# Node sums of edge features: one-hot as weights in four 32-column strips, features streamed, sums transposed on TensorE

## The chip, the core and the metric

The kernel runs on one NeuronCore of a Trainium2 chip. The metric is the device time of one execution in microseconds (us).

## What is computed

Two graph layers on 3125 nodes with 128 features and 53125 edges, whose targets `dst` are sorted. The change touches `agg` of the second layer only, the sum of the edge features over the edges of each target node.

```python
def layer0(x, edge_row, edge_col, edge_vals, weight):
    msgs = x[edge_col] * edge_vals[:, None]
    return segment_sum(msgs, edge_row, n) @ weight
def layer1(x, edge_attr, u, W1, b1, ..., edge_dst):
    agg = segment_sum(edge_attr, edge_dst, n)
    h = concatenate([x, agg, u_exp], axis=1)
    h = layer_norm(relu(h @ W1 + b1), g1, be1)
    h = layer_norm(relu(h @ W2 + b2), g2, be2)
    return h @ W3 + b3
x = layernorm(x + layer0(x, src, dst, edge_weight, L0_weight))
x = layernorm(x + layer1(x, edge_attr_128, u, W1, b1, ...))
```

## The kernel before, in words

The nodes are cut into 25 tiles of W = 125. For each tile a window of 2304 consecutive edges is read, P = 128 partitions by J = 18 edges each, that holds all its edges. The program has two stages. The edge stage goes over the 25 windows; the dense stage goes over the 25 tiles and builds the adjacency blocks of layer 0 (L959), multiplies them with x (L972), and runs the matrices and norms of both layers, pipelined over the tiles.

In window g of the edge stage, the engines do this, each in its own order of instructions, with counting semaphores between them:

- VectorE: own_count (L687), the one-hot of the next window (L663), the rank (L696), the values (L701), the running count of the next window (L670), `at_rank` (L708), and 7 of the 18 slices of `at_node` (L711). `at_node[p][e, j, n]` is 1 where edge (e, j) has node n of the tile as its target.
- ScalarE (`keep`): the other 11 slices of `at_node` (distances L462, relu L467), then for the window before (`keep_sums`) two copies of the records (L479, L484) and the copy of the feature sums from PSUM to `agg1` (L488).
- TensorE (`window_step`): the count products of the next window (`count_ranks`, L893 and L894), 18 float16 products into `rec_ps` (L908), and 18 float32 products into `agg1_ps` (L917). After that group comes the semaphore `agg1_mm`, for which ScalarE's copy, VectorE's and ScalarE's next writing of `at_node`, and SP's loading of features four windows on wait.
- SP loads the features of a window (L386) into a ring of four buffers; POOL loads parts of the index columns (L289).

The 18 products of L917 are the ones that the change rewrites. Their weights are the features, 128 edges by 128 features, and the one-hot is streamed, 125 nodes, so that the sums stand with the features on the partitions, which is how the dense stage wants them (`agg1_own`):

```python
MM(agg1_ps[p][:, 0:W], attr[k][:, j * D:(j + 1) * D], at_node[p][:, j, :],
   start=(j == 0), stop=(j == J - 1))
```

The index columns are prepared in three parts: windows 0, 1 to 6, and 7 to 24. At windows 0 and 6 (`new_part`) VectorE prepares the next part before it counts, and TensorE does the count products of the next window behind L917 and not ahead of L908. After window 24 TensorE makes the products of the bias row (L926 to L928, 3 columns of weights) and of the flag (L930). ScalarE copies the row, POOL splits it in a chain (L345 to L359), and the dense stage takes it.

Of the kernel before, what the change touches and what calls it, by code (L numbers as in the profile page):

```python
# [23 lines left out]
ALU = mybir.AluOpType  # L24
ACT = mybir.ActivationFunctionType
AX = mybir.AxisListType

P = 128
N_NODES = 3125
N_EDGES = 53125  # L30
D = 128
D_U = 16
W = 125
TILES = N_NODES // W
J = 18
# [12 lines left out]
PAIR = 2  # L48
# [5 lines left out]
STAGES = 4  # L54
ROUND = 12582912.0
EPS = 1e-5
SPLIT = 3
N_ROW_STEPS = 3 * SPLIT - 1 + 2
FJ = ROW // TILES
# [4 lines left out]
def wait_count(engine, semaphore, count):  # L64

    if isinstance(count, int) and count <= 0:
        return
    engine.wait_ge(semaphore, count)
# [5 lines left out]
def gnn(nc, x, src, dst, edge_attr, edge_weight, w0, u, w1, b1, g1, be1, w2, b2, g2, be2, w3, b3, out):  # L74
    with ExitStack() as ctx:
        def sb(name, shape, dt=F32):
            return ctx.enter_context(nc.sbuf_tensor(name, shape, dt))
# [19 lines left out]
        ident, ident16 = sb("ident", [P, P]), sb("ident16", [P, P], F16)  # L97
# [28 lines left out]
        start = sb("start", [1, TILES], I32)  # L126
# [17 lines left out]
        def carve(parts, shape, dt=F32):  # L144
# [14 lines left out]
        attr = [carve(P, [J * D]) for _ in range(RING)]  # L159
        at_rank = [carve(P, [J // 2, P * 2], F16).rearrange("p h (r c) -> p h r c", c=2) for _ in range(PAIR)]  # L160
        values = [carve(P, [J, B * FIELDS], F16) for _ in range(PAIR)]
        at_node = [carve(P, [J, W]) for _ in range(PAIR)]
# [25 lines left out]
        records = sb("records", [P, TILES, FIELDS, SLOTS, 2], F16)  # L188
        agg1 = sb("agg1", [D, TILES, W])
# [5 lines left out]
        cover = sb("cover", [P, 2])  # L195
        covered = sb("covered", [P, len(PART_ENDS)])
        flag_f = sb("flag_f", [1, 2])
        flag = sb("flag", [1, 1], I32)


        x_own = [sb(f"x_own{i}", [W, D]) for i in range(PAIR)]
        agg1_own = sb("agg1_own", [D, W])
        agg0_t = sb("agg0_t", [D, W])

# [8 lines left out]
        banks = [bank(f"bank{i}") for i in range(8)]  # L213
        base_ps, rec_ps, agg1_ps, start_ps, flag_ps = banks[0:2], banks[2:4], banks[4:6], banks[6], banks[7]
# [7 lines left out]

        names = """iota number rank_no ones before ident zeroed eps dst_in sampled below below_n start_sum start_f start bucket_end node_no
            x_in weights_in u_rep ones_bf row_mm row row_steps setup checked in_set count base own_count rank at_rank values at_node lo1_now distance at_node_act
            rec_mm agg1_mm records agg1 cover cover_sum flag_f flag
            tgt1h src1h weighted adj_mm adj agg_mm agg0 x_own agg1_own
            layer_mm relu sums stats mean_var std rstd offset normed result turn_mm turned kept
            gen_turn gen_zeroed gen_in gen_x gen_dve gen_mm gen_step gen_done step""".split()
        s = {n: sem(f"s_{n}") for n in names}
# [14 lines left out]
        def cols(t, g):  # L244

            return t[:, bass.ds(g, 1), :].rearrange("p a j -> p (a j)")
# [12 lines left out]
        def edge_windows(engine, step):  # L259

            for g in range(FIRST):
                step(g, g % RING)
            with engine.Fori(0, (TILES - FIRST) // RING) as turn:
                for k in range(FIRST, FIRST + RING):
                    step(turn * RING + k, k % RING)
# [31 lines left out]
        def _(pool):  # L297
# [12 lines left out]
                           channel_multiplier=0, allow_small_or_imprecise_dtypes=True).then_inc(s["iota"], 1)  # L310
# [6 lines left out]
                                    pattern=[[1, P]], channel_multiplier=-1).then_inc(s["before"], 1)  # L317
            nc.gpsimd.memset(ident16[:], 0.0).then_inc(s["ident"], 1)
            pool.wait_ge(s["ident"], 1)
            nc.gpsimd.affine_select(out=ident16[:], in_=ident16[:], compare_op=ALU.not_equal, fill=1.0, base=0,  # L320
                                    pattern=[[-1, P]], channel_multiplier=1).then_inc(s["ident"], 1)
            pool.wait_ge(s["start"], 1)
            for part in (1, 2):
                low, high = part_of(part)
# [1 line left out]
                load_columns(pool, [weights, targets], high - ON_POOL[part], high, s_window_in_pool[part])  # L326
            nc.gpsimd.iota(node_no[:], pattern=[[1, P]], base=0, channel_multiplier=0,
                           allow_small_or_imprecise_dtypes=True).then_inc(s["node_no"], 1)
            nc.gpsimd.memset(ident[:], 0.0).then_inc(s["ident"], 1)
            pool.wait_ge(s["ident"], 3)  # L330
            nc.gpsimd.affine_select(out=ident[:], in_=ident[:], compare_op=ALU.not_equal, fill=1.0, base=0,
                                    pattern=[[-1, P]], channel_multiplier=1).then_inc(s["ident"], 1)
            nc.gpsimd.memset(extra0[:], 0.0).then_inc(s["zeroed"], 1)
            nc.gpsimd.memset(eps[:], EPS).then_inc(s["eps"], 1)
            nc.gpsimd.memset(ones_bf[:], 1.0).then_inc(s["ones_bf"], 1)
# [110 lines left out]
        def _(act):  # L446
# [7 lines left out]
            def keep(g, k):  # L454
                p = k % PAIR

                wait_count(act, s["distance"], g - PAIR + 1)
                nc.scalar.activation(lo1_now[p][:], cols(dst_lo1, g), ACT.Copy).then_inc(s["lo1_now"], 1)
                act.wait_ge(s["lo1_now"], g + 1)
                wait_count(act, s["at_node_act"], g)  # L460
                for j in range(ON_ACT):
                    i = nc.scalar.activation(distance[:, j, :], node_no_f, ACT.Abs, scale=-1.0,  # L462
                                             bias=lo1_now[p][:, j:j + 1])
                i.then_inc(s["distance"], 1)
                act.wait_ge(s["distance"], g + 1)
                wait_count(act, s["agg1_mm"], g - PAIR + 1)
                nc.scalar.activation(at_node[p][:, 0:ON_ACT, :], distance[:], ACT.Relu, scale=-1.0,  # L467
                                     bias=ones[:, 0:1]).then_inc(s["at_node_act"], 1)
                if not (isinstance(g, int) and g == 0):
                    keep_sums(g - 1, 1 - p)  # L470
                if isinstance(g, int) and g + 1 in PART_ENDS:

                    act.wait_ge(s["setup"], n_setup * (PART_ENDS.index(g + 1) + 2))

            def keep_sums(g, p):
                act.wait_ge(s["rec_mm"], g + 1)
                by_bucket = rec_ps[p][:, 0:FIELDS * B].rearrange("p (b f) -> p b f", f=FIELDS)

                nc.scalar.activation(  # L479
                    records[:, 0:TILES, :, bass.ds(g, 1), :].rearrange("p t f a c -> p t f (a c)"),  # L480
                    by_bucket[:, 0:TILES, :].unsqueeze(3).to_broadcast([P, TILES, FIELDS, 2]), ACT.Copy) \
                    .then_inc(s["records"], 1)

                nc.scalar.activation(  # L484
                    records[:, bass.ds(g, 1), :, TILES:SLOTS, :].rearrange("p a f s c -> p (a f) (s c)"),
                    by_bucket[:, TILES:B, :].rearrange("p c f -> p f c").to_broadcast([P, FIELDS, 2]), ACT.Copy).then_inc(s["records"], 1)
                act.wait_ge(s["agg1_mm"], g + 1)
                nc.scalar.activation(cols(agg1, g), agg1_ps[p][:, 0:W], ACT.Copy).then_inc(s["agg1"], 1)  # L488

            act.wait_ge(s["setup"], n_setup)  # L490
            edge_windows(act, keep)
            keep_sums(TILES - 1, (TILES - 1) % PAIR)
            act.wait_ge(s["row_mm"], 1)
            nc.scalar.activation(row[:], row_ps, ACT.Copy).then_inc(s["row"], 1)

# [384 lines left out]
        def _(pe):  # L880
            MM = nc.tensor.matmul
# [6 lines left out]
            def count_ranks(g, p):  # L888

                pe.wait_ge(s["count"], g + 1)  # L890
                wait_count(pe, s["own_count"], g - PAIR + 1)
                to = base_ps[p][:, 0:B * J].rearrange("p (b j) -> p b j", j=J)
                MM(to, before[:], count[p][:, :, J - 1:J].to_broadcast([P, B, J]), start=True, stop=False)  # L893
                MM(to, ident16[:], count[p][:], start=False, stop=True).then_inc(s["base"], 1)  # L894

            count_ranks(0, 0)

            def window_step(g, k):
                p = k % PAIR
                new_part = isinstance(g, int) and g + 1 in PART_ENDS  # L900
                if not new_part:
                    count_ranks(g + 1, 1 - p)

                pe.wait_ge(s["at_rank"], g + 1)
                pe.wait_ge(s["values"], g + 1)
                wait_count(pe, s["records"], 2 * (g - PAIR + 1))
                for j in range(J):
                    i = MM(rec_ps[p][:, 0:FIELDS * B], at_rank[p][:, j // 2, :, j % 2], values[p][:, j, :],  # L908
                           start=(j == 0), stop=(j == J - 1))
                i.then_inc(s["rec_mm"], 1)  # L910

                pe.wait_ge(s["at_node"], g + 1)
                pe.wait_ge(s["at_node_act"], g + 1)
                pe.wait_ge(s_attr_in[k], 16 * (g // RING + 1) if isinstance(g, int) else 16 + 4 * (g - k))
                wait_count(pe, s["agg1"], g - PAIR + 1)
                for j in range(J):
                    i = MM(agg1_ps[p][:, 0:W], attr[k][:, j * D:(j + 1) * D], at_node[p][:, j, :],  # L917
                           start=(j == 0), stop=(j == J - 1))
                i.then_inc(s["agg1_mm"], 1)
                if new_part:  # L920
                    count_ranks(g + 1, 1 - p)

            edge_windows(pe, window_step)
            pe.wait_ge(s["weights_in"], 16 * n_weights)
            pe.wait_ge(s["u_rep"], 2)
            MM(row_ps[:, 0:D], u_rep[:], w1u_sb[:], start=True, stop=True)  # L926
# [138 lines left out]
```

## Time and profile before

| what | us |
|---|---|
| median of 3 runs (lowest, highest) | 488.52 (488.48, 488.98) |
| the profiled execution | 489.86 |
| its span, first to last instruction | 488.2 |
| TensorE / VectorE / ScalarE busy | 423.6 / 425.6 / 316.3 |

The profile shows one execution. The span is what the instructions cover, the execution's time also has what lies around it. Engines are named PE (TensorE matmul), PEld (its weight loads), DVE (VectorE), ACT (ScalarE) and POOL. Times within the trace count from the span's start. A matmul's duration contains its way through the array, so it is longer than the step from one start to the next.

### The profile page before, as it was taken

Reading aid. Unit: us, or ns where it says so; the run is one execution under the profiler, and the core shown is the slowest. Engines: PE = TensorE matmul, PEld = TensorE weight load, DVE = VectorE, ACT = ScalarE, POOL = GpSimd, SP = SyncE. Lnnn points to the kernel's source line nnn. Section 1 sums busy time; section 2 is a strip of 40 time slices with the busy share of each in tenths; the row PEclk is TensorE's granted clock in tenths of the full one; section 3 lists DMA queues with packets and bytes.
Section 4 is the critical chain, followed back from the end, with each engine's and each line's share of the span. In section 5 each row is a group of like instructions: output and inputs, shape, how many; then the busy total and the mean of one; then the engine's idle time right before and its main releaser. Section 6 shows DMA issues by size and latency. Waiting matters only on the chain.

```text
span 488.2 us, 13030 instructions
## 1 busy us (share of the span) xinstructions
PE 423.6 (87%) x4388; PEld 399.2 (82%) x4388; DVE 425.6 (87%) x703; ACT 316.3 (65%) x852; POOL 55.8 (11%) x77
## 2 busy tenths in 40 slices
PE   0639874988888998799999999999999999999943
PEld 0529773887877888799999999999999999999931
DVE  4699999999999999999898998999899899989233
ACT  2285838688888884356666666766666676666631
POOL 5445500000000000891000000000000000000000
PEclk9969995999999999899999999999999999999975
DMA  3466636754555520000000000000000000000000
GB/s 119 116 205 204 215 112 205 278 189 172 187 187 188 189 97 0 1 1 2 2 9 5 5 7 8 5 5 5 5 5 7 9 5 5 5 5 5 13 5 16
DMA packets 17709, 34.25 MB, mean 70 GB/s; under 512 B 6795, under 2 KB 14485, under 8 KB 14485
## 3 DMA queue, kind: packets, MB, share of 16 engines
q1 hardware_dynamic: 15940, 33.53, 20.0%
q0 software_dynamic: 1312, 0.38, 0.7%
q8 instruction: 13, 0.21, 0.2%
q10 hardware_dynamic: 432, 0.03, 0.1%
q14 instruction: 12, 0.09, 0.1%
HBM read 32.33 MB, written 1.60 MB: 70 GB/s over the span
## 4 chain that ended last, share of the span: by engine, by line
PE 56%; DVE 25%; issue 9%; POOL 5%; DMA 2%; POOLq 1%; DVEq 1%; ACT 1%
PE bank L972 29%; PE bank L959 13%; DVE count L670 5%; DVE arena L708 4%; DVE arena L711 4%; DVE rank_all L696 4%; PE bank L917 3%; PE bank L1016 3%; DVE own_count L687 2%; POOL row_own L353 2%; PE bank L981 2%; PE bank L993 1%; PE bank L1014 1%; PE bank L1013 1%; PE bank L1011 1%
## 5 line engine op out<-in xcount | busy, mean ns | idle before, releaser
L972 PE MATMUL bank<-arena,x_sb 125*128 125x125 f32 x1250 | 160.4, 279 | 0.0
L972 PEld LDWEIGHTS bank<-arena,x_sb 125*128 125x128 f32 x1250 | 147.2, 192 | 2.7
L514 ACT ACTIVATE arena<-bank 125x500 f32<-125x500 f32 (+1 forms) x175 | 96.4, 559 | 78.9 <-PE bank L972 39.6
L917 PE MATMUL bank<-arena 128*128 128x125 f32 x900 | 111.2, 284 | 0.7
L917 PEld LDWEIGHTS bank<-arena 128*128 128x128 f32 x900 | 107.1, 199 | 2.6 <-issue 1.7
L743 DVE TENSOR_TENSOR arena<-arena,records 128x3328 f16<-128x3328 f16 x50 | 95.2, 1905 | 0.0
L959 PE MATMUL bank<-arena 128*128 128x125 f16 x1300 | 85.1, 220 | 3.1 <-DVE arena L743 3.1
L462 ACT ACTIVATE arena<-number,lo_now 128x125 f32<-128x125 f32 x275 | 82.4, 386 | 0.8
L959 PEld LDWEIGHTS bank<-arena 128*128 128x128 f16 x1300 | 79.6, 99 | 3.8 <-issue 3.2
L738 DVE TENSOR_TENSOR arena<-records,node_no 128x3328 f16<-128x3328 f16 x25 | 48.3, 1932 | 1.1 <-issue 0.2
L734 DVE TENSOR_TENSOR arena<-records,node_no 128x3328 f16<-128x3328 f16 x25 | 47.5, 1901 | 0.0
L908 PEld LDWEIGHTS bank<-arena 128*128 128x128 f16 x450 | 23.5, 103 | 28.4 <-issue 16.9
L908 PE MATMUL bank<-arena 128*128 128x104 f16 x450 | 27.1, 219 | 16.9 <-DVE arena L708 16.9
L467 ACT ACTIVATE arena<-arena,ones 128x1375 f32<-128x1375 f32 x25 | 36.1, 1443 | 0.8
L708 DVE TENSOR_TENSOR arena<-rank_all,rank_no 128x2304 f16<-128x2304 f16 x25 | 33.4, 1338 | 0.0
L565 ACT ACTIVATE normed<-to_norm,offset,rstd 125x128 f32<-125x128 f32 x69 | 29.2, 484 | 1.7 <-DVE offset L860 1.7
L670 DVE TENSOR_TENSOR_SCAN count<-scan_mask,in_set 128x468 f16<-128x468 f16 x26 | 29.3, 1128 | 0.1
L893 PE MATMUL bank<-count,before 128*128 128x468 f16 x26 | 10.2, 393 | 21.7 <-DVE count L670 21.7
L701 DVE TENSOR_TENSOR arena<-in_set,field 128x1872 f16<-128x1872 f16 x25 | 28.2, 1127 | 0.0
L820 DVE SCALAR_TENSOR_TENSOR agg_t<-bank,extra 128x125 f32<-128x125 f32 x25 | 7.2, 289 | 23.3 <-PE bank L972 23.3
L711 DVE TENSOR_TENSOR arena<-number,dst_lo 128x875 f32<-128x875 f32 x25 | 26.6, 1064 | 0.0
L696 DVE TENSOR_REDUCE rank_all<-own_count 128x468 f16 (+1 forms) x25 | 24.8, 992 | 0.1
(119 smaller groups left out, 440.8 us busy)
## 6 DMA issues: line engine op xcount, KB each, us to landing
arena<-in_edge_attr SPq DMA_DIRECT2D x25, 1152.0 KB, 5.2
x_sb<-in_x SPq DMA_DIRECT2D x1, 1562.5 KB
out<-result SPq DMA_DIRECT2D x25, 62.5 KB
win_src<-in_src SPq DMA_DIRECT2D x24, 9.0 KB, 2.9
win_w<-in_edge_weight POOLq DMA_DIRECT2D x24, 9.0 KB, 2.5
win_dst<-in_dst POOLq DMA_DIRECT2D x17, 9.0 KB, 3.4
dst_all<-in_dst SPq DMA_DIRECT2D x1, 207.5 KB
w_sb<-in_L_gnn_W SPq DMA_DIRECT2D x2, 64.0 KB
```

The costliest lines, as they stand in the source:

```text
L462: i = nc.scalar.activation(distance[:, j, :], node_no_f, ACT.Abs, scale=-1.0, bias=lo1_now[p][:, j:j + 1])
L514: nc.scalar.activation(adj[k][:, 0:n], adj_ps[k][0:W, 0:n], ACT.Copy).then_inc(s["adj"], 1)
L670: nc.vector.tensor_tensor_scan(count[p][:].rearrange("p b j -> p (b j)"), scan_mask[:].rearrange("p b j -> p (b j)"), in_set[p][:, :, 0], ...
L708: TT(at_rank[p], rank.rearrange("p (h c) -> p h c", c=2).unsqueeze(2).to_broadcast(halves), rank_no[:].unsqueeze(1).to_broadcast(halves), ...
L711: TT(at_node[p][:, ON_ACT:J, :], node_no_f.unsqueeze(1).to_broadcast([P, J - ON_ACT, W]), cols(dst_lo1, g)[:, ON_ACT:J].unsqueeze(2).to_br ...
L734: TT(by_pairs(tgt1h[p]), from_records(b, 1), every_node, ALU.is_equal).then_inc(s["tgt1h"], 1)
L738: TT(by_pairs(src1h), from_records(b, 0), every_node, ALU.is_equal).then_inc(s["src1h"], 1)
L743: TT(by_pairs(weighted[p][k]), by_pairs(src1h), from_records(b, 2 + k), ALU.mult).then_inc(s["weighted"], 1)
L908: i = MM(rec_ps[p][:, 0:FIELDS * B], at_rank[p][:, j // 2, :, j % 2], values[p][:, j, :], start=(j == 0), stop=(j == J - 1))
L917: i = MM(agg1_ps[p][:, 0:W], attr[k][:, j * D:(j + 1) * D], at_node[p][:, j, :], start=(j == 0), stop=(j == J - 1))
L959: i = MM(adj_ps[k][:, c * W:(c + 1) * W], tgt1h[p][:, slot, :], weighted[p][part][:, slot, 0:W], start=(part == 0), stop=(part == PARTS - 1))
L972: i = MM(agg0_ps[p][:, 0:W], rows, adj[ORDER[p][q]][:, c * W:(c + 1) * W], start=(slot == 0), stop=(slot == SLOTS - 1))
```

## The change

In the edge stage the operands of the float32 products trade places. The one-hot is now the weights, in four strips of the nodes (32, 32, 32 and 29 columns), each of which writes its own 32 partitions of the PSUM bank, and the 128 features are streamed for each strip. The sums come out with the nodes on the partitions. ScalarE copies them to `agg1_rows`; TensorE turns them over with a transpose (`turn_rows`) into bank 6 or 7, one window later; ScalarE copies the turned sums to `agg1` (`keep_turned`). The float32 identity is made ahead of POOL's loads, since the edge stage now needs it. After window 24, TensorE turns the last window and waits for the last copy before the row products.

```diff
+QUAD = 32
+QUADS = -(-W // QUAD)
...
+        agg1_rows = [sb(f"agg1_rows{i}", [W, D]) for i in range(PAIR)]
...
@@ POOL: ahead of the wait for s["start"] and of its loads
+            nc.gpsimd.memset(ident[:], 0.0).then_inc(s["ident"], 1)
+            pool.wait_ge(s["ident"], 3)
+            nc.gpsimd.affine_select(out=ident[:], in_=ident[:], compare_op=ALU.not_equal, fill=1.0, base=0,
+                                    pattern=[[-1, P]], channel_multiplier=1).then_inc(s["ident"], 1)
...
@@ ScalarE
                 if not (isinstance(g, int) and g == 0):
                     keep_sums(g - 1, 1 - p)
+                if not (isinstance(g, int) and g <= 1):
+                    keep_turned(g - 2, p)
...
                 act.wait_ge(s["agg1_mm"], g + 1)
-                nc.scalar.activation(cols(agg1, g), agg1_ps[p][:, 0:W], ACT.Copy).then_inc(s["agg1"], 1)
+                wait_count(act, s["rows_turned"], g - PAIR + 1)
+                nc.scalar.activation(agg1_rows[p][:], agg1_ps[p][0:W, 0:D], ACT.Copy).then_inc(s["agg1_rows"], 1)
+
+            def keep_turned(g, p):
+                act.wait_ge(s["rows_turned"], g + 1)
+                nc.scalar.activation(cols(agg1, g), banks[6 + p][:, 0:W], ACT.Copy).then_inc(s["agg1"], 1)
...
             keep_sums(TILES - 1, (TILES - 1) % PAIR)
+            keep_turned(TILES - 2, (TILES - 2) % PAIR)
+            keep_turned(TILES - 1, (TILES - 1) % PAIR)
...
@@ TensorE
+            pe.wait_ge(s["ident"], 4)
+
+            def turn_rows(g, p):
+
+                pe.wait_ge(s["agg1_rows"], g + 1)
+                wait_count(pe, s["agg1"], g - PAIR + 1)
+                nc.tensor.transpose(banks[6 + p][:, 0:W], agg1_rows[p][:], ident[0:W, 0:W]).then_inc(s["rows_turned"], 1)
...
-                wait_count(pe, s["agg1"], g - PAIR + 1)
+                wait_count(pe, s["agg1_rows"], g - PAIR + 1)
                 for j in range(J):
-                    i = MM(agg1_ps[p][:, 0:W], attr[k][:, j * D:(j + 1) * D], at_node[p][:, j, :],
-                           start=(j == 0), stop=(j == J - 1))
+                    for q in range(QUADS):
+                        nodes = slice(q * QUAD, min((q + 1) * QUAD, W))
+                        i = MM(agg1_ps[p][nodes, 0:D], at_node[p][:, j, nodes], attr[k][:, j * D:(j + 1) * D],
+                               start=(j == 0), stop=(j == J - 1))
                 i.then_inc(s["agg1_mm"], 1)
+                if not (isinstance(g, int) and g == 0):
+                    turn_rows(g - 1, 1 - p)
...
             edge_windows(pe, window_step)
+            turn_rows(TILES - 1, (TILES - 1) % PAIR)
+            pe.wait_ge(s["agg1"], TILES)
```

TensorE in the edge stage, a window's end and the next window's start, before (L893, L894 the count products, L908 the records, L917 the feature sums):

```order
L917 MATMUL bank<-arena 128x125 x18
L893 MATMUL bank<-count,before 128x468
L894 MATMUL bank<-count,ident 128x468
L908 MATMUL bank<-arena 128x104 x18
L917 MATMUL bank<-arena 128x125 x18
```

and with the change, where L938 are the strips, L915 the transpose, and L905, L906 and L927 the same products as L893, L894 and L908:

```order
L938 MATMUL bank<-arena 32x128 x3
L938 MATMUL bank<-arena 29x128
L915 MATMUL bank<-ident,agg_rows 128x125
L905 MATMUL bank<-count,before 128x468
L906 MATMUL bank<-count,ident 128x468
L927 MATMUL bank<-arena 128x104 x18
L938 MATMUL bank<-arena 32x128 x3
L938 MATMUL bank<-arena 29x128
```

The two rows of L938 come 18 times in a window; a transpose of the window before stands between the group and the next count products.

ScalarE in the loop of the edge stage, before, one window:

```order
L462 ACTIVATE arena<-number,lo_now 128x125 x11
L467 ACTIVATE arena<-arena,ones 128x1375
L479 ISA
L479 ACTIVATE records<-bank 128x100x2
L484 ISA
L484 ACTIVATE records<-bank 128x4x2
L488 ISA
L488 ACTIVATE agg<-bank 128x125
```

and with the change (L465 and L470 make `at_node`, L484 and L489 are the copies of the records):

```order
L465 ACTIVATE arena<-number,lo_now 128x125 x11
L470 ACTIVATE arena<-arena,ones 128x1375
L484 ISA
L484 ACTIVATE records<-bank 128x100x2
L489 ISA
L489 ACTIVATE records<-bank 128x4x2
L494 ACTIVATE agg_rows<-bank 125x128
L498 ISA
L498 ACTIVATE agg<-bank 128x125
```

The one copy of the sums has become two: L494 of window g-1, and behind it L498 of the turned sums of window g-2.

## Rows read from the trace of the kernel before

**Rows 1.** The page: busy us, share and instructions of each engine.
```profile
PE 423.6 (87%) x4388; PEld 399.2 (82%) x4388; DVE 425.6 (87%) x703; ACT 316.3 (65%) x852; POOL 55.8 (11%) x77
```
**Rows 2.** Stretches: length, busy PE, PEld, DVE, ACT, POOL, granted clock, DMA.
```profile
34.00:41.30 7.30, 7.23 (x54) 7.23 (x55) 7.30 (x9) 2.44 (x6) 3.64 (x7) 0.66 0.51 172
120.00:190.00 70.00, 61.72 (x617) 55.67 (x616) 70.00 (x78) 59.98 (x177) 0.00 (x0) 1.00 0.42 152
```
**Rows 3.** Order of time, PE, 157 to 164 us: start us, us, instruction, idle before.
```profile
157.28 0.36 PE L893 MATMUL bank<-count,before 128*128 128x468 f16 x1
...
159.49 4.28 PE L917 MATMUL bank<-arena 128*128 128x125 f32 x36
163.61 0.36 PE L893 MATMUL bank<-count,before 128*128 128x468 f16 x1
```
**Rows 4.** Order of time, ACT, 151 to 158 us.
```profile
151.81 3.30 ACT L462 ACTIVATE arena<-number,lo_now 128x125 f32<-128x125 f32 x11
...
155.14 1.45 ACT L467 ACTIVATE arena<-arena,ones 128x1375 f32<-128x1375 f32 x1
...
157.57 0.28 ACT L488 ACTIVATE agg<-bank 128x125 f32 x1 [0.70 <-PE bank L917]
```
**Rows 5.** Line L917: duration ns min/median/max, first and last start.
```profile
L917 PEld LDWEIGHTS bank<-arena x900: 186/192/333, 19.2 to 195.2; 128*128 128x128 f32 x180
L917 PE MATMUL bank<-arena x900: 274/275/537, 19.3 to 195.3; 128*128 128x125 f32 x180
```
**Rows 6.** Order of time, PE and PEld, behind the last window.
```profile
195.50 0.38 PE L926 MATMUL bank<-w1u_sb,u_rep 17*3 17x128 f32 x2
...
195.94 0.38 PE L928 MATMUL bank<-b_sb,ones 1*3 1x128 f32 x2
...
196.25 0.30 PEld L930 LDWEIGHTS bank<-cover,ones 128*128 128x128 f32 x2 [0.22 <-issue]
```
**Rows 7.** Order of time, PE, windows 0, 1 and the start of 2.
```profile
19.27 5.51 PE L917 MATMUL bank<-arena 128*128 128x125 f32 x36
...
34.07 1.74 PE L908 MATMUL bank<-arena 128*128 128x104 f16 x18 [0.29 <-DVE arena L708]
35.60 5.86 PE L917 MATMUL bank<-arena 128*128 128x125 f32 x36
41.30 0.36 PE L893 MATMUL bank<-count,before 128*128 128x468 f16 x1
...
41.70 0.99 PE L908 MATMUL bank<-arena 128*128 128x104 f16 x18
42.52 4.25 PE L917 MATMUL bank<-arena 128*128 128x125 f32 x36
```
**Rows 8.** Order of time, PE, window 7.
```profile
81.72 1.74 PE L908 MATMUL bank<-arena 128*128 128x104 f16 x18 [0.29 <-DVE arena L708]
83.26 5.93 PE L917 MATMUL bank<-arena 128*128 128x125 f32 x36
89.02 0.36 PE L893 MATMUL bank<-count,before 128*128 128x468 f16 x1
```
**Rows 9.** Order of time, DVE: own_count of windows 1 and 7, start of the third part.
```profile
28.59 0.63 DVE L687 TENSOR_TENSOR own_count<-bank,in_set 128x468 f16<-128x468 f32 x1
...
65.83 0.32 DVE L613 TENSOR_SCALAR dst_q<-win_dst 128x324 f32<-128x324 int32 x1
...
76.25 0.63 DVE L687 TENSOR_TENSOR own_count<-bank,in_set 128x468 f16<-128x468 f32 x1
```
**Rows 10.** Order of time: a transpose group on PE, the last copy on ACT.
```profile
240.51 0.48 PE L981 MATMUL bank<-ident,normed 125*128 125x125 f32 x3
...
195.61 0.28 ACT L488 ACTIVATE agg<-bank 128x125 f32<-128x125 f32 x1 [3.93 <-PE bank L917]
```
**Rows 11.** Order of time, POOL, ahead of its first load.
```profile
5.79 0.67 POOL L320 TENSOR_SCALAR_AFFINE_SELECT ident<-ident 128x128 f16<-128x128 f16 x1
9.86 0.76 POOL L289 DMA_DIRECT2D win_w<-in_edge_weight  x1 [3.40 <-issue]
```

More of the change, by code:

```diff
@@ L224, in gnn @@
             x_in weights_in u_rep ones_bf row_mm row row_steps setup checked in_set count base own_count rank at_rank values at_node lo1_now distance at_node_act
-            rec_mm agg1_mm records agg1 cover cover_sum flag_f flag
+            rec_mm agg1_mm agg1_rows rows_turned records agg1 cover cover_sum flag_f flag
             tgt1h src1h weighted adj_mm adj agg_mm agg0 x_own agg1_own
@@ L328, in _ @@
                            allow_small_or_imprecise_dtypes=True).then_inc(s["node_no"], 1)
[L329 to L332, printed above, removed]
             nc.gpsimd.memset(extra0[:], 0.0).then_inc(s["zeroed"], 1)
```

## The prediction

> **What bounds the kernel now.** The page first: VectorE 87% busy, TensorE 87%, so the shares decide nothing; the stages do [rows 1]. The table by stretches comes next. In the edge stage, 11 windows between 120 and 190 us, VectorE is busy 70.00 of 70.00 us, TensorE 61.72 and ScalarE 59.98 [rows 2]: VectorE sets the pace there. The order of time on TensorE shows one window: a count product at 157.28, the 36 passes of L917 at 159.49, the next count product at 163.61 [rows 3]. A window lasts 6.33 us, and the group that the change rewrites holds TensorE for 4.12 of them, 0.114 a pass. What TensorE needs when it doesn't wait is seen two windows after the start: counts 0.40 (41.30 to 41.70), L908 0.82 (41.70 to 42.52), L917 4.12, together 5.34 us [rows 3, 7]. So it has 0.99 us to spare in a window. The test for the change is whether the new group takes more than that spare time.
>
> **What a float32 product costs.** 18 products a window are 36 passes: each stands in the trace as two pairs of weight load and matmul (900 records for 450 products) [rows 5]. With 3 columns of weights and 128 streamed, L926 and L928 start 0.44 us apart with four passes between: 0.110 a pass [rows 6]. So streaming 128 float32 columns is what holds TensorE, whatever the weights' width. The two loads of L930, 128 columns each, lie 0.30 - 0.19 = 0.11 apart [rows 6]; a load of 32 columns is then an estimated 0.027.
>
> **The change part by part.**
> (a) The group. Each of the 18 products becomes four, of 32, 32, 32 and 29 weight columns, all streaming 128 features: 72 products, 144 passes instead of 36. One after the other they are 144 x 0.110 = 15.8 us. Strips use different columns of the array, so two of them could stream together. But both passes of a product stand behind one another on the same strip, and the next strip's pair comes only after them; if matmuls start in program order, at most the second pass of one strip runs beside the first of the next. A strip then costs 0.110 + d, where d is the delay from the second pass to the next strip's first. No row shows d. Lower bound 0 (the next strip's load is wholly hidden), upper bound 0.046, the shortest step of a whole pair in this trace (L908) [rows 7]. I take 0.027, the estimated load of 32 columns, as the rows nearest to a strip are those of L930. X, the group's time in a window, is 72 x 0.137 = 9.86 us (7.92 to 11.2).
> The Trainium skill, "TensorE: Matmul & The Clock Gate", Part 3, says that matmuls in different tiles start about 4 ns apart and that they never overtake; by it X would be 72 x 0.114 = 8.2 us and the time 572 (an estimate). No row here shows a strip.
> (b) Fixed costs. A full-width group beside a narrow one costs a gap: from the last pass of L917, at 195.3, to L926 0.20 instead of 0.11, from L928's second pass, at 196.05, to L930 0.20 again [rows 5, 6], so 0.09 each, twice a window. The new transpose L915 is one pass, 0.11 (L981, three in 0.48 with 0.27 for the last) [rows 10]. TensorE's window: 0.40 + 0.82 + 0.18 + 0.11 + X = 1.51 + X. It bounds when X is over 4.82, 33 ns a pass; with 9.86 a window lasts 11.4 us.
> (c) ScalarE copies agg1_rows and later the turned sums, 0.28 each instead of one of 0.28 [rows 4]: 5.5 us busy of 6.33 a window now [rows 2], 5.8 of 11.4 then. Its new waits (s_rows_turned) are for a transpose issued right behind a group that it has just waited for. Nothing is late: the relu for window g+2 is ready 0.28 + 0.28 + 3.30 + 1.45 = 5.3 us, and a small copy, after group g [rows 4], when TensorE is still in group g+1. TensorE's new waits are for copies of the window before. Cost 0; without the long windows, 0.28 would still fit.
> (d) VectorE gets idle time. It needs 6.3 us a window, and its preparation of the third part (from 65.83, own_count of window 7 at 76.25) [rows 9] is hidden: it may start once group 4 is done and own_count of window 7 is then due after 0.6 + 5.5 + 1.1 + 10.4 = 17.6 us, while windows 5 and 6 run for 22.8.
> (e) POOL makes the float32 identity ahead of its loads. The extra memset and select (the one for float16 takes 0.67) [rows 11] lie in its 3.40 us of waiting before the load at 9.86. Cost 0. SP's feature loads wait for the group four windows back and have more time than before. Cost 0.
>
> **The sum**, as times at which TensorE goes on, warm unless said. Window 0: group starts at 19.27 as before, 1.23 of cold excess (5.51 against 4.28) [rows 3, 7], X, one gap: 20.59 + X. The count products of window 1 stand behind it, 0.60 to VectorE's own_count, then 5.48 to L908 (28.59 to 34.07) [rows 7, 9]: 26.67 + X. Window 1: L908 at the lower clock 1.53, cold excess of the group 5.70 - 4.12 = 1.58 (granted clock 0.66 there) [rows 2, 7], X, gaps and transpose 0.29: 30.07 + 2X. Windows 2 to 6: 5 x (1.51 + X), less the 0.40 of counts that come later: 37.22 + 7X. Window 7: 0.60, then 5.47 (76.25 to 81.72) [rows 8, 9], L908 1.54, cold excess 5.76 - 4.12 = 1.64 [rows 8], 0.29: 46.76 + 8X. Windows 8 to 24: 17 x (1.51 + X): 72.43 + 25X. Then the tail, which had nothing: end of the last pass 0.17, copy 0.28, transpose 0.27, copy 0.28 and four hand-overs of 0.04 (L488 starts 0.31 after the last pass of L917, which lasts 0.275) [rows 5, 10], 1.17 in all. L926 starts at 73.6 + 25X instead of 195.50. All behind it (the POOL chain on row, the dense stage) hangs on that moment and keeps its length. So the shift is 25X - 121.9 us; with X = 9.86 it is +124.6.
> The profiled execution took 489.86, 1.66 more than its span of 488.2; the median shown is 488.52. The forecast for the median is 488.52 + 124.6 = **613.1 us**.
>
> **Rivals.**
> 1. Strips do not stream together: the column position is honoured but a matmul waits until the one before has streamed. For it: no matmul in the trace starts within 0.046 of another. Against it: nothing here uses strips. X = 15.84, shift 274.1, time 763.
> 2. As 1, and the load no longer hides behind the matmul, since all strips use the same rows. 144 x (0.110 + 0.027) = 19.7, time 860. Against it: today's loads of 192 ns lie beside matmuls that start every 0.114 [rows 3, 5], on the same rows of the array. The Trainium skill, same page and part, says that a load overlaps running matmuls only when the row group differs. By that rule the trace of before disagrees.
> 3. More overlap than program order allows, down to the shortest pair step: 144 x 0.046 = 6.6, time 532.
> 4. Not slower: strips and passes overlap so far that VectorE keeps the pace. Then only the groups on the path count, of windows 0, 1, 7 and 24, and the tail of 1.2: 4 x (X - 4.12) + 1.2. It falls below zero from X < 3.8, 26 ns a pass. At half the shortest pair step, 23 ns, X is 3.3 and the time 486.6. Between that point and 4.8 it is 489 to 492. Against it: one strip's 36 passes alone hold it for 36 x 0.110 = 3.96 us.
> 5. The order of the program may not be that of the array, or instructions may arrive too slowly for 288 in a window: 0.04 us each is what the forecast needs, and the L908 group already gets them at 0.023 [rows 7]. Anything between forecast and rival 1.
>
> **Chances.** Forecast (565 to 647) 0.57; rival 5 (647 to 750) 0.08; rival 1 0.21; rival 2 0.05; rival 3 0.06; rival 4 0.03. The range takes in the forecast's bounds and rival 1 with today's 0.114 a pass: 560 to 778; it leaves out 0.14 by these numbers. The forecast's own range is 565 to 647. A measurement of this kernel tells about 0.2% (1 us) from no change: slower 0.97, within it 0.02, faster 0.01.
>
> **What would show it.** In the windows by the steady part: TensorE near 100% busy with a period of 11.4 us, VectorE about 55%. Starts of L938 on TensorE by turns 0.110 and some 0.03 apart (forecast), all 0.110 (rival 1), all 0.137 (rival 2). ACT L494 and L498 at 0.28 each. The gap before L926 longer by 1.2 us. From L926 to the end 292.7 us as before. A shift that isn't 25X - 121.9 for the X that the trace shows would make the sum wrong; starts of different strips that aren't closer than 0.110 would make step (a) wrong.

## The result

The change is slower by 1.2%: 494.81 us (median of 4 runs, 494.04 to 496.15) against 488.75 (488.48 to 489.57), ratio 1.0122 with a 95% interval of 1.0093 to 1.0150. The forecast was 613.1 us with a range of 560 to 778. The sign came, the size did not: of 124.6 us of loss 6 are there.

The page of the profiled execution, with the strips as L938:

```profile
PE 428.2 (87%) x7113; PEld 397.0 (80%) x7113; DVE 426.6 (86%) x703; ACT 322.2 (65%) x877; POOL 56.5 (11%) x77
...
q8 instruction: 24, 0.39, 0.3%
...
L938 PE MATMUL bank<-arena 128*32 128x128 f32 (+1 forms) x3600 | 108.7, 279 | 5.5 <-issue 5.0
L938 PEld LDWEIGHTS bank<-arena 128*32 128x32 f32 (+1 forms) x3600 | 100.1, 112 | 10.1 <-issue 7.8
```

There are 3600 passes where there were 900 [rows 5], and TensorE is busy 4.6 us more in all (428.2 against 423.6). One window on TensorE in order of time, to be held against [rows 3]:

```profile
157.08 4.13 PE L938 MATMUL bank<-arena 128*32 128x128 f32 x144
161.14 0.33 PE L915 MATMUL bank<-ident,agg_rows 125*128 125x125 f32 x1
161.31 0.36 PE L905 MATMUL bank<-count,before 128*128 128x468 f16 x1
161.51 0.36 PE L906 MATMUL bank<-count,ident 128*128 128x468 f16 x1
162.50 1.00 PE L927 MATMUL bank<-arena 128*128 128x104 f16 x18 [0.63 <-DVE arena L720]
163.43 4.13 PE L938 MATMUL bank<-arena 128*32 128x128 f32 x144
```

From the group's start to the transpose pass 4.06 us, of which 0.09 are the gap: X is 3.97 us, not 9.86. 144 passes take about what 36 took (4.12), 0.028 a pass. The window lasts 6.35 us instead of 6.33, TensorE still waits for VectorE's `at_rank` (L720) before L927, and the table by stretches says the same:

```profile
120.00:190.00 70.00, 63.16 (x1826) 54.87 (x1819) 69.53 (x78) 62.42 (x187) 0.00 (x0) 1.00 0.43 156
```

VectorE 69.53 of 70 as before; TensorE has not become the bound [rows 2]. So the 5.2 us by which the span grew (493.4 against 488.2) must lie elsewhere. (The medians are 6.1 apart; the profiled execution of before was 1.1 us above its median, that of the change 0.2.) The same moments in both traces show where they come in:

| moment | before | change | shift |
|---|---|---|---|
| first count product of window 8 | 89.02 | 89.00 | -0.02 |
| group of window 8 starts | 90.24 | 90.32 | +0.08 |
| group of window 13 starts | 121.69 | 125.82 | +4.13 |
| group of window 24 starts | 191.32 | 195.38 | +4.06 |
| first row product (L926, now L951) | 195.50 | 200.60 | +5.10 |
| end of the span | 488.2 | 493.4 | +5.2 |

4.1 us come in over windows 8 to 12, nothing over the twelve after them, 1.0 us behind the last window, and 0.1 in the dense stage. The order of time on TensorE between 88 and 126 us has the first part:

```profile
90.32 0.63 PE L938 MATMUL bank<-arena 128*32 128x128 f32 x12
91.44 3.70 PE L938 MATMUL bank<-arena 128*32 128x128 f32 x128 [0.49 <-issue]
96.55 0.41 PE L938 MATMUL bank<-arena 128*32 128x128 f32 x4 [1.41 <-issue]
...
103.21 1.51 PE L938 MATMUL bank<-arena 128*32 128x128 f32 x46 [1.81 <-issue]
...
117.51 0.36 PE L905 MATMUL bank<-count,before 128*128 128x468 f16 x1 [1.18 <-issue]
...
123.11 1.30 PE L938 MATMUL bank<-arena 128*32 128x128 f32 x40 [1.24 <-issue]
```

TensorE stops four times in the middle of groups and once behind a transpose, for 6.1 us in all, with no wait on any engine ("issue"). TensorE's spare time of those windows takes up 2 of these, 4.1 move the end. Behind 125 us there is no such stop. These windows are the last straight one and the first turn of the loop of four. The tail is the second part:

```profile
199.45 0.79 PE L915 MATMUL bank<-ident,agg_rows 125*128 125x125 f32 x2
200.60 0.38 PE L951 MATMUL bank<-w1u_sb,u_rep 17*3 17x128 f32 x2 [0.37 <-ACT agg L498]
```

### The profile page after: what moved, and what is told of

It is laid out like the page before. It is cut to its first block, busy times and chain, and to the rows that moved or that the text cites. A ratio compares the mean times of both kernels' runs of the same rounds, so it can differ in the third digit from the quotient of the medians.

```text
span 493.4 us, 18551 instructions
## 1 busy us (share of the span) xinstructions
PE 428.2 (87%) x7113; PEld 397.0 (80%) x7113; DVE 426.6 (86%) x703; ACT 322.2 (65%) x877; POOL 56.5 (11%) x77
## 4 chain that ended last, share of the span: by engine, by line
PE 66%; DVE 21%; issue 9%; DMA 2%; POOLq 1%; ACT 1%; DVEq 1%; POOL 0%
PE bank L997 31%; PE bank L984 15%; PE bank L938 7%; DVE count L682 4%; DVE arena L720 4%; DVE rank_all L708 3%; PE bank L1041 3%; DVE arena L723 3%; PE bank L927 2%; PE bank L1006 2%; DVE own_count L699 2%; PE bank L1018 1%; PE bank L1039 1%; PE bank L1038 1%; PE bank L1036 1%
## 5 line engine op out<-in xcount | busy, mean ns | idle before, releaser
L938 PE MATMUL bank<-arena 128*32 128x128 f32 (+1 forms) x3600 | 108.7, 279 | 5.5 <-issue 5.0
L938 PEld LDWEIGHTS bank<-arena 128*32 128x32 f32 (+1 forms) x3600 | 100.1, 112 | 10.1 <-issue 7.8
L465 ACT ACTIVATE arena<-number,lo_now 128x125 f32<-128x125 f32 x275 | 82.5, 386 | 0.8
L927 PEld LDWEIGHTS bank<-arena 128*128 128x128 f16 x450 | 23.8, 103 | 22.2 <-issue 15.4
L927 PE MATMUL bank<-arena 128*128 128x104 f16 x450 | 27.1, 219 | 11.7 <-DVE arena L720 11.5
L470 ACT ACTIVATE arena<-arena,ones 128x1375 f32<-128x1375 f32 x25 | 36.1, 1445 | 0.8
L720 DVE TENSOR_TENSOR arena<-rank_all,rank_no 128x2304 f16<-128x2304 f16 x25 | 33.5, 1338 | 0.0
L905 PE MATMUL bank<-count,before 128*128 128x468 f16 x26 | 10.0, 386 | 22.7 <-DVE count L682 21.5
```

The costliest lines, as they stand in the source:

```text
L720: TT(at_rank[p], rank.rearrange("p (h c) -> p h c", c=2).unsqueeze(2).to_broadcast(halves), rank_no[:].unsqueeze(1).to_broadcast(halves), ...
L938: i = MM(agg1_ps[p][nodes, 0:D], at_node[p][:, j, nodes], attr[k][:, j * D:(j + 1) * D], start=(j == 0), stop=(j == J - 1))
```

## How can 144 passes take 4 us?

The narrowest stretch, 30 ns at the start of one group, by shape, gives the key:

```profile
L938 PE MATMUL bank<-arena 128*32 128x128 f32 x3 | 0.3, 297 | 0.0
L938 PE MATMUL bank<-arena 128*29 128x128 f32 x1 | 0.3, 296 | 0.0
```

(131.635 to 131.665 us.) Four passes start within 30 ns, and one of them has 29 columns: it belongs to the fourth strip. In the program both passes of a product stand together, so this one is seventh. The second passes of the strips, numbers 2, 4, 6 and 8, come only 0.13 us behind the first one. So passes 2, 4 and 6 did not hold back pass 7. The experiments put the passes in other orders to find out what does.

**run2, run3, run6, run18: how many products of one strip stand in a row.** The edit, with n = 2, 3, 6 and 18 (the change itself is n = 1):

```diff
-                for j in range(J):
-                    for q in range(QUADS):
+                for j0 in range(0, J, n):
+                    for q, j in [(q, j) for q in range(QUADS) for j in range(j0, j0 + n)]:
```

Expected of n = 2:

> The strips in runs of two products: four passes on strip 0, four on strip 1, and so on. Theory Q: a strip takes 0.109 us for each of its passes, and a pass that waits for its own strip does not hold back passes of other strips that stand behind it in the program. Then the group stays at 3.9 to 4.5 us a window and the time near 495. Theory R: a narrow strip streams 128 columns in 0.027 us by itself, one pass after another; the group stays at 3.9 us too. Theory O, the one of the prediction: starts keep the program's order and a pass waits for its strip. Then a run of four passes costs 3 x 0.110 plus one short step, the group 7 us or more, and the time over 550.

Expected of n = 18:

> All 18 products of strip 0, then all of strip 1, and so on: 36 passes in a row on one strip. Theory R: order does not matter, group 3.9 us, time about 494. Theory Q: strips can share time only as far ahead as the engine looks for a pass that may start; with 36 passes in a row the group is much longer, up to 144 x 0.109 = 15.7 us, and the time by 25X - 121.9 above 488.5 between 600 and 760.

n = 2 took 498.48 us (one run), n = 18 took 733.22. A window of run18:

```profile
406.95 14.69 PE L938 MATMUL bank<-arena 128*32 128x128 f32 x144
421.56 0.33 PE L915 MATMUL bank<-ident,agg_rows 125*128 125x125 f32 x1
```

X is 14.5 us. Theory R falls: a narrow strip does not stream faster, it takes 0.109 us a pass like any other, and 36 in a row are 3.9 us for each of the four strips. Theory O falls with run2, whose group takes 4.03 us (202.35 - 198.23 less the gap of 0.09), 0.06 more than in the change:

```profile
198.23 4.19 PE L938 MATMUL bank<-arena 128*32 128x128 f32 x144
```

There the fourth strip's first pass is thirteenth in the program, and it starts within 60 ns of the first (185.36 to 185.42 us of run2, by shape):

```profile
L938 PE MATMUL bank<-arena 128*32 128x128 f32 x3 | 0.3, 297 | 0.0
L938 PE MATMUL bank<-arena 128*29 128x128 f32 x1 | 0.3, 295 | 0.0
```

So strips work side by side as long as the engine gets to their instructions. In run18 it gets to the next strip late: the next strip's first pass starts 6 ns after the 33rd of the 36 of the strip before, with three still to come. That suggested a depth of four passes for each strip, and n = 3 was to tell it from one common list:

> Runs of three products, six passes on one strip. run18 showed that the next strip's first pass starts 6 ns after the 33rd of 36, with three passes still waiting; run2 showed no loss. Theory Q4: each strip takes at most four passes ahead, the running one included, and the program's order holds up everything behind a fifth. Then two passes of each six are waited for, 8 x 0.109 = 0.87 us for 24 passes, the group 5.2 to 5.5 us, a window about 6.9, the time 500 to 506. Theory W: one common list of some 13 or more passes in which any may start; then six passes a strip are inside it and the group stays near 4.0, the time near 498.

run3 took 530.54 us, more than either theory said:

```profile
196.71 6.54 PE L938 MATMUL bank<-arena 128*32 128x128 f32 x144
203.18 0.33 PE L915 MATMUL bank<-ident,agg_rows 125*128 125x125 f32 x1
```

X is 6.4. The common list falls. The depth of four stays, but my sum of it lacked two terms that the trace of run3 shows: each change of strip costs 0.03 us more, and the last four passes still have to end. With them a run of P passes costs (P - 4) x 0.109 + 0.03: 24 x 0.248 + 0.4 = 6.35. This was then put to a forecast with n = 6 (its terms add up to 11.2, for which the expectation writes 11.1):

> Runs of six products, twelve passes on one strip. From run3 the border between two strips costs 0.03 us and a strip takes four passes ahead; so of twelve passes eight are waited for: 8 x 0.109 + 0.03 = 0.902 us a run, 12 runs = 10.8 us and 0.4 for the last four passes' end. X is about 11.1, and by the sum of the prediction, 25X - 121.9 above a span of 488.2, the span is 644 us (640 to 650 with some late instructions). If the depth were three or five passes instead of four, X would be 12.4 or 9.8 and the span 676 or 611.

run6: span 649.0 us; the group stood 11.36 us from start to transpose, so X is 11.3:

```profile
330.87 11.43 PE L938 MATMUL bank<-arena 128*32 128x128 f32 x144
342.23 0.33 PE L915 MATMUL bank<-ident,agg_rows 125*128 125x125 f32 x1
```

That fits a depth of four and not three or five. The rule that the four runs bear: a strip takes up to four passes ahead, the running one among them; a fifth stops everything behind it in the program. With n = 1 or 2 no strip's fifth pass is seen to hold up the others, all four stream at once, and a pass costs about 0.109 / 4 = 0.027. run2 was 3 us slower than the change all the same, in its one execution; its trace has 7.4 us of stops like those of the next section instead of 6.1.

The Trainium skill, "TensorE: Matmul & The Clock Gate", Part 3, has tiles that start some 4 ns apart: the sets of four in the change start 6 to 7 ns apart. It also has matmuls starting and ending strictly in the program's order. The traces of the change and of run2 disagree: the seventh and the thirteenth pass start ahead of the second.

## Where the 6 us come from

**swap_full and strips64.** `QUAD = 125` and `QUAD = 64` for 32: operands swapped and sums turned as in the change, with one product of 125 columns or two strips.

> The operands swapped and the sums turned as in the change, but one product of 125 weight columns and not four strips: 36 passes a window as before. It leaves only the turning. Theory S (the change's loss is mostly instructions that arrive late in the first pass through the loop, 3.8 us, and 1.0 us of tail): this kernel is 1.0 to 1.5 us slower than before, ratio 1.002 to 1.003, with no idle time inside the groups. Theory T (the loss is the turning, in every window): 5 to 6 us slower as the change is, ratio 1.012.

> Two strips of 64 and 61 columns: 72 passes a window. Theory Q: each strip takes 0.109 for a pass and both run side by side, group 36 x 0.109 = 3.9 us as with four strips. Theory S: half of the added instructions, so the late instructions cost less than the 3.8 us of the change; time 490 to 493. Theory T: 5 to 6 us slower than before as the change is.

swap_full: 490.12 us (12 runs), ratio 1.0029 (1.0014 to 1.0044). strips64: 489.83 (12 runs), ratio 1.0023 (1.0011 to 1.0034). Neither has a stop inside a group in its trace. In strips64 72 passes take the time of 144:

```profile
190.78 4.15 PE L938 MATMUL bank<-arena 128*64 128x128 f32 x72
```

So turning the sums costs 1.1 to 1.4 us, and theory T, that it costs the whole loss, falls. Two strips side by side work as four do.

**feature_strips32.** The other half alone: no operands swapped, nothing turned, only 144 passes for 36.

```diff
-                    i = MM(agg1_ps[p][:, 0:W], attr[k][:, j * D:(j + 1) * D], at_node[p][:, j, :],
-                           start=(j == 0), stop=(j == J - 1))
+                    for q in range(D // STRIP):
+                        i = MM(agg1_ps[p][q * STRIP:(q + 1) * STRIP, 0:W],
+                               attr[k][:, j * D + q * STRIP:j * D + (q + 1) * STRIP], at_node[p][:, j, :],
+                               start=(j == 0), stop=(j == J - 1))
```

> The kernel before, with the features still the weights, cut into four strips of 32 features, and the one-hot streamed: 144 passes a window, no turning, no new copy, no new tail. Theory S (late instructions cost the change 3.8 us, the turning 1.2): 3 to 4 us slower than before, ratio 1.006 to 1.009, with idle time inside the groups in windows 8 to 12 only. Theory T (turning costs it): no slower than before.

492.8 us (6 runs), ratio 1.0081 (1.0063 to 1.0100): 4.0 us. The table of waits on TensorE:

```profile
PE bank L919 <- issue: 9.3, 7, 2.9
```

Nothing but the number of instructions has changed, and the loss is there. With the turning's 0.0029 it makes 1.011, against 1.0122 of the change. The places are not all as expected: of the 7 stops, which end between 51.47 and 123.45 us, four lie in windows 3 to 6 and three in the windows that were named. The code of those early windows also stops in late_turn (four times, 1.9 us) and in run2 (three times, 1.2 us), whose windows hold as many instructions as the change's, and not in the change or in change_again.

**straight13.** The change with `FIRST = 13`.

> The change, with 13 windows written out ahead of the loop and not 9. Theory S: idle time of TensorE inside the groups comes where its code runs for the first time and nothing else makes it wait; windows 8 to 12 are now straight code and 13 to 16 the first turn of the loop, so there are more such windows: 2 to 5 us slower than the change. Theory L (the jump into the loop or the bulk loads near 90 us make them): the idle time moves to window 13 and on, or stays at 90 to 123 us, and the time stays at 495.

495.7 us (4 runs), ratio 1.0144 (1.0127 to 1.0161). The change itself, run beside other kernels with the expectation

> The change itself once more, on the same chip as the other two: ratio 1.009 to 1.015, and idle time of TensorE inside its groups again only up to about 125 us, if it comes with the first time that the code runs.

gave 495.29 us, ratio 1.0137 (1.0120 to 1.0154), and its last stop ends at 124.33 us, as expected. So straight13 is no slower that can be told; the 2 to 5 us did not come, and the time stayed at 495 as theory L said. Four of its five stops also stand where theory L had them, at 90 to 124 us (the first ends at 90.46). Only the last is new; the change has none behind 125 us. In order of time:

```profile
95.29 0.41 PE L938 MATMUL bank<-arena 128*32 128x128 f32 x4 [1.13 <-issue]
...
102.74 2.77 PE L938 MATMUL bank<-arena 128*32 128x128 f32 x43 [2.60 <-issue]
...
123.69 1.25 PE L938 MATMUL bank<-arena 128*29 128x128 f32 x34 [1.34 <-issue]
...
143.63 1.07 PE L938 MATMUL bank<-arena 128*32 128x128 f32 x29 [1.65 <-issue]
```

The last one lies in what is now the first turn of the loop, 53 us behind the bulk loads near 90 us, so these loads alone do not make the stops. That the jump alone makes them falls too, since there are stops ahead of the loop in both kernels.

What the stops go with shows in the DMA packets of the traces. The queue q8 of the page loads instructions in packets of 16 KB, and their number grows with TensorE's instructions: 13 before and in swap_full, 17 in strips64, 24 in the change, 30 in straight13. In the change, in us:

| q8 packet starts | lands | TensorE stops | goes on | landing to going on |
|---|---|---|---|---|
| 89.13 | 90.11 | 90.95 | 91.44 | 1.33 |
| 94.02 | 95.10 | 95.14 | 96.55 | 1.45 |
| 100.85 | 101.83 | 101.39 | 103.21 | 1.38 |
| 114.91 | 115.87 | 116.33 | 117.51 | 1.64 |
| 120.94 | 121.87 | 121.87 | 123.11 | 1.24 |

Seven traces (the change, change_again, late_turn, straight13, feature_strips32, run2, run3) have 39 stops of over 0.25 us in their edge stages without a wait on an engine, and every one of them ends 1.2 to 1.7 us behind the landing of such a packet. From 125.2 us to the dense stage the change loads none, and there is no stop. The early windows fit as well. Three packets start at 49.2 to 49.7, 54.6 to 55.0 and 59.8 to 60.4 us in the three traces that stop there (feature_strips32, late_turn, run2). In the change, change_again and straight13, which do not stop there, the same three start at 45.5 to 47.5, 50.0 to 51.9 and 55.5 to 56.9. The number of instructions alone does not make the stops: run6 and run18 load the same 24 packets and have no such stop in their edge stage. There 288 instructions take 11.3 and 14.5 us and not 4; run3, at 6.4, has two stops (0.83 and 1.46 us). So the reading is that TensorE gets through new code faster than it arrives. The traces bear it in every stop, but no run hastened or delayed a load; and why a packet starts when it does stays open. It isn't traffic that stretches the packet: the one at 89.13, with the DMA engines full (busy share 1.02 from 89.1 to 90.1 us), took 0.98 us, and the one at 120.94, with them nearly idle (0.06 from 120.9 to 121.9), 0.93.

A second cost can follow. In straight13, change_again, late_turn, feature_strips32 and run2 TensorE stopped for 2.1 to 2.9 us up to 102 to 104 us, and the granted clock fell from 1.00 to 0.50 (2.4 to 1.2 GHz) by the end of it (in straight13 it is 0.50 from 103.0 to 105.5 us). The 43 passes at 102.74 above took 2.77 us at it. In the change, whose stop there lasted 1.81 us, the clock stayed at 1.00, and 46 passes took 1.51.

**late_turn.** The tail: the last window's transpose goes into bank 3, behind the row products, and ScalarE copies the row first.

```diff
-            turn_rows(TILES - 1, (TILES - 1) % PAIR)
-            pe.wait_ge(s["agg1"], TILES)
+            pe.wait_ge(s["agg1"], TILES - 2)
...
+            pe.wait_ge(s["agg1_rows"], TILES)
+            nc.tensor.transpose(banks[3][:, 0:W], agg1_rows[0][:], ident[0:W, 0:W]).then_inc(s["rows_turned"], 1)
+            pe.wait_ge(s["agg1"], TILES - 1)
             pe.wait_ge(s["cover"], 3)
```

> The change, with the last window's transpose and copy put behind the row products, so that the POOL chain on the row and the flag start about 1 us earlier. If the tail costs what the trace shows (L926 0.20 us after the last pass before, 1.4 us after it now), this is 0.8 to 1.1 us faster than the change, ratio to before 1.010 instead of 1.012. If the dense stage starts by something else (VectorE's one-hots), it gains nothing.

494.3 us (4 runs), ratio 1.0114 (1.0096 to 1.0133), against 1.0137 of change_again. The medians differ by 1.0 us, but the intervals overlap. The trace is clearer: from the start of the last group to the first row product 4.32 us (197.00 to 201.32) instead of 5.22 (195.38 to 200.60).

```profile
197.00 4.13 PE L939 MATMUL bank<-arena 128*32 128x128 f32 x144
...
201.32 0.38 PE L951 MATMUL bank<-w1u_sb,u_rep 17*3 17x128 f32 x2
```

**dense_strips64: strips where TensorE is the bound.** L972 of the kernel before in two strips of 64 features:

```diff
-                        i = MM(agg0_ps[p][:, 0:W], rows, adj[ORDER[p][q]][:, c * W:(c + 1) * W],
-                               start=(slot == 0), stop=(slot == SLOTS - 1))
+                        for h in range(D // STRIP0):
+                            i = MM(agg0_ps[p][h * STRIP0:(h + 1) * STRIP0, 0:W],
+                                   rows[:, h * STRIP0:(h + 1) * STRIP0], adj[ORDER[p][q]][:, c * W:(c + 1) * W],
+                                   start=(slot == 0), stop=(slot == SLOTS - 1))
```

> The kernel before, with the products of the dense stage (L972) cut into two strips of 64 features, where TensorE is the bound. Two passes side by side should take 0.109 x 125 / 128 = 0.107 instead of 0.1115 a pass: 1300 x 0.005 = 6 us gained. Four groups a tile stand between full-width ones, eight gaps of 0.09 us each: 18 us lost. Theory G (gap of 0.09 at each change of width): 8 to 14 us slower. Theory H (gaps are hidden in a busy stage): 4 to 6 us faster.

504.64 us (4 runs), ratio 1.0333 (1.0316 to 1.0350): 16.0 us slower by the medians (13.9 by the spans), at or past theory G's upper end of 14 and on its side. One tile:

```profile
393.54 1.27 PE L960 MATMUL bank<-arena 128*128 128x125 f16 x20
394.75 3.66 PE L974 MATMUL bank<-arena,x_sb 125*64 125x125 f32 x64
398.34 1.05 PE L960 MATMUL bank<-arena 128*128 128x125 f16 x16
399.32 0.43 PE L974 MATMUL bank<-arena,x_sb 125*64 125x125 f32 x4
```

The same four starts in the trace of before are 383.98, 385.08, 388.70 and 389.58. The 20 full-width products hold TensorE 1.21 us up to the next group instead of 1.10, the 16 hold it 0.98 instead of 0.88; the 64 half-width passes take 3.59 instead of 3.62, with the gap behind them in it. Each change of width costs 0.1 us; without its gap the longest group takes 3.49 instead of 3.62, so streaming two strips side by side gains 0.13 on it, less than the two changes cost. The Trainium skill, "TensorEngine Tiling (Array Packing)", Key Properties, says that a change of tiling mode drains the engine; the trace agrees, with 0.1 us.

No version here beats the kernel before.

## Why the prediction was wrong

- **What bounds the kernel before:** right. VectorE paces the edge stage and TensorE had 1 us to spare. That TensorE would become the bound fell with X: the point from which the change would bite, 33 ns a pass or X = 4.82, is not reached: X is 3.97.
- **Step (a), the failing one:** "if matmuls start in program order, at most the second pass of one strip runs beside the first of the next". They don't start in program order across strips. A pass that waits for its own strip lets those of other strips by, until a strip has four. The step named its condition, but it took a condition of the whole queue from a trace in which only one strip, the full width, was ever in use. The sign that the prediction names for it, starts by turns 0.110 and some 0.03 apart, did not come: the four strips start 7 ns apart. X was 2.5 times too large (9.86 for 3.97), and with it nearly all of the 124.6 us.
- **The bounds on d** (0 to 0.046) were bounds within that picture, so the true value, four passes in 0.109, lay outside them and outside the range. Rival 4, the mechanism that came, had 0.03; by its sum X = 3.97 gives 0.6 us of loss, 489.1, so the time that came, 494.8, lies outside it too. What I held against it, that one strip's 36 passes take 3.96 us, is right and is the X that came, so it spoke for X = 3.96 as much as against X < 3.8.
- **Streaming time of a pass**, 0.110 whatever the width: right (0.109 in every order). Strips working side by side at all: right, though not by the one pass a strip that step (a) allowed; rival 1's one after the other did not come, nor did rival 2's exposed loads.
- **The sum 25X - 121.9** is for a TensorE that is the bound. For X = 3.97 it gives -22.7 and says nothing, as VectorE keeps the pace. With the measured X of run3, run6 and run18 (6.38, 11.27, 14.52) it gives spans of 525.8, 648.1 and 729.3; measured were 528.9, 649.0 and 731.6. So the wrong forecast came from one term; the chain of stages is good to 1 to 3 us there.
- **Fixed costs:** the gap of 0.09 as expected. The transpose holds TensorE 0.17 us (161.14 to 161.31) and not 0.11, which costs nothing while VectorE paces. ScalarE's second copy and POOL's earlier identity cost nothing, as said. The tail was put at 1.2 and is 1.0.
- **Missed:** instructions arriving late. Rival 5 named it and priced it from L908's pace in the steady part, where it doesn't occur; it comes once, for 4.1 of the 5.2 us by which the span grew.

## What to carry to other kernels

Column strips of a float32 product give next to no time over one full-width product: four passes side by side take 0.109 us, one full-width pass 0.114. They could pay where the weights would be narrow anyway; no run here had such weights. Put the strips' instructions in turn, no more than four passes of one strip in a row, or they stand one after the other, and keep full-width and narrow products apart, since each change costs 0.1 us. And count the instructions of a change, not only its time on the array: 4 times the passes cost 4 us here although they took no longer, where the code ran for the first time at full pace. When a price hangs on an order rule that the trace has never put to use, give its failure a chance of its own, not a tail.

## What was not expected of the hardware

- A strip of 32 columns takes four passes ahead (X = 4.0 us for n = 1 and 2, 6.4, 11.3 and 14.5 for n = 3, 6 and 18), and passes of different strips start out of the program's order.
- 144 pairs of weight load and matmul go through in 3.97 us, 13.8 ns an instruction, once the code has run before. Met for the first time, the same code stops for 0.3 to 2.9 us at a time in the traces here, and each stop ends 1.2 to 1.7 us behind the landing of a 16 KB packet of instructions.
